# Turning the keys of all heads with DMAs, and eight orders an engine, in a 24-visit attention pipeline

**Profile.** How to read it: one execution, slowest core, us unless ns; L and a number is a source line. 1 busy time by engine, 2 the same in 40 slices (tenths; PEclk the granted TensorE clock), 3 DMA queues, 4 the chain that set the end, 5 groups by cost and what they waited for, 6 DMA issues and landing times.

```text
span 385.1 us, 10978 instructions
## 1 busy us (share of the span) xinstructions
PE 327.4 (85%) x3577; PEld 222.2 (58%) x3577; DVE 299.3 (78%) x1511; ACT 218.8 (57%) x484; POOL 165.2 (43%) x536
## 2 busy tenths in 40 slices
PE   1959967996489796999999999998898888888886
PEld 0914723482154364677777777776666566666665
DVE  4999999999964666878787878787889797886531
ACT  3145110133024364697878787877795958767552
POOL 5424322557512302627272626263546545351422
PEclk9988555568969898999999999999999999999999
DMA  5698200086001112121111111111111011111000
GB/s 143 181 256 236 72 1 2 5 224 231 0 1 27 29 29 31 29 30 29 29 31 29 31 29 30 29 32 27 30 30 25 6 30 29 29 31 27 18 17 31
DMA packets 36447, 20.43 MB, mean 53 GB/s; under 512 B 27898, under 2 KB 34910, under 8 KB 36264
## 3 DMA queue, kind: packets, MB, share of 16 engines
q1 hardware_dynamic: 36392, 19.75, 21.2%
HBM read 12.82 MB, written 0.62 MB: 35 GB/s over the span
## 4 chain that ended last, share of the span: by engine, by line
DVE 41%; PE 39%; ACT 7%; issue 5%; DMA 3%; POOL 3%; SPq 1%; ACTq 0%; DVEq 0%
PE ps L946 31%; DVE grow L1497 4%; DVE nmax L1800 4%; DVE top L1552 3%; DVE trow L1497 3%; DMA skw_r<-brief 3%; DVE beta L1531 2%; PE ps L1336 2%; PE ps L1271 2%; DVE den L1537 2%; DVE tfac L1545 2%; DVE lead L1519 2%; DVE late L1519 2%; DVE brief L1787 1%; ACT L795 1%
## 5 line engine op out<-in xcount | busy, mean ns | idle before, releaser
L1800 DVE TENSOR_REDUCE nmax<-ps 128x4 f32<-128x512 f32 x96 | 62.3, 685 | 29.0 <-PE ps L946 29.0
L778 ACT ACTIVATE skw_t<-ps 128x512 f32<-128x512 f32 x96 | 54.0, 595 | 7.2 <-PE ps L946 7.2
L448 POOL TENSOR_TENSOR root<-grow,half 32x1 f32<-32x1 f32 x64 | 34.8, 544 | 53.3 <-DVE grow L1497 52.9
L946 PE MATMUL ps<-skw_r 54*128 54x128 bf16 x768 | 46.3, 221 | 3.9 <-DMA skw_r<-brief 2.7
L946 PEld LDWEIGHTS ps<-skw_r 54*128 54x128 bf16 x768 | 29.3, 95 | 18.1 <-issue 12.3
L946 PE MATMUL ps<-mT_t,fc1w_t 128*128 128x256 f32 (+1 forms) x130 | 36.6, 381 | 1.4 <-ACT mT_t L824 0.9
L946 PE MATMUL ps<-fc2w,skw_r 128*128 128x144 f32 (+1 forms) x240 | 34.9, 292 | 0.5 <-ACT skw_r L842 0.5
L557 POOL TENSOR_TENSOR x<-x,skw_r 128x144 f32<-128x144 f32 x24 | 11.8, 491 | 53.7 <-DVE skw_r L1840 53.5
L946 PEld LDWEIGHTS ps<-fc2w,skw_r 128*128 128x128 f32 (+1 forms) x240 | 31.2, 190 | 3.7 <-issue 2.1
L562 POOL TENSOR_TENSOR rstd<-vare,nhalf 128x1 f32<-128x1 f32 x24 | 13.3, 553 | 42.5 <-DVE vare L1720 27.5
L946 PE MATMUL ps<-nmT,sel 64*128 64x128 bf16 x384 | 27.8, 218 | 0.0
(11 more groups left out here) (269 smaller groups left out, 855.7 us busy)
## 6 DMA issues: line engine op xcount, KB each, us to landing
gmod<-spread_mods SPq DMA_DIRECT2D x3, 1408.0 KB, 13.0
adaw_t<-in_ada SPq DMA_DIRECT2D x3, 432.0 KB
tails<-in_tail SPq DMA_DIRECT2D x3, 427.1 KB
skw_t<-in_skw SPq DMA_DIRECT2D x1, 1024.0 KB
fc1w_t<-in_fc SPq DMA_DIRECT2D x3, 320.0 KB
fc2w<-in_fc SPq DMA_DIRECT2D x3, 288.0 KB
skw_r<-brief SPq DMA_TRANSPOSE x48, 2.5
qkvw_t<-in_qkv SPq DMA_DIRECT2D x3, 216.0 KB
```

The costliest lines, as they stand in the source:

```text
L448: g.tensor_tensor(root[:, p, j:j + 1], grow[:, i % 4, 0:1], half[:], ALU.pow).then_inc(root_ready, 1)
L778: a.activation(prob[g].rearrange("p i t -> p (i t)"), ps[:, 2 + g % 2, :], ACT.Exp, scale=SCALE).then_inc(prob_ready, 1)
L946: return pe.matmul(o, lhsT, rhs, start=start, stop=stop, skip_group_check=True)
L1800: d.tensor_reduce(nmax[:, v % 2, first:first + 7:2], ps[:, 6 + g % 2, :].rearrange("p (i t) -> p i t", i=4), AX_X, ALU.max, negate=True).t ...
```

**Starting point.**

- time, median of 3 runs: 385.02 us (384.62 to 385.73)
- profiled execution: time, span: 386.86 us, 385.1 us
- TensorE busy (matmul): 327.4 us, 85% of the span
- VectorE busy: 299.3 us, 78%
- ScalarE busy: 218.8 us, 57%
- GpSimd busy: 165.2 us, 43%
- chain that ended last: DVE 41%, PE 39%, ACT 7%, issue 5%, DMA 3%, POOL 3%

**Task.**

```python
def block(x, c):                       # B, T, C = 8, 128, 144; H, HD = 16, 9
    shift_a, scale_a, gate_a, shift_m, scale_m, gate_m = split(silu(c) @ W_ada + b_ada, 6)
    h = norm(x) * (1 + scale_a) + shift_a
    q, k, v = heads(h @ W_qkv + b_qkv)           # block 3: q, k = rmsnorm(q), rmsnorm(k)
    a = softmax(q @ k.T / sqrt(HD)) @ v
    x = x + gate_a * (merge(a) @ W_proj + b_proj)
    h = norm(x) * (1 + scale_m) + shift_m
    return x + gate_m * (gelu(h @ W_fc1 + b_fc1) @ W_fc2 + b_fc2)
```

**Patch.** The TensorE transposes of the keys, their PSUM bank and `k_out` go. A third transposing DMA, issued ahead of the two others, turns the keys of heads 0 to 7. Every engine has eight orders of its slots in place of four: even and odd for the first slots, the last slots, the third block and the rest. The last two visits' MLP, which stood in straight code behind the loop, moves into the loop. `max_turn` moves one slot later; `q_out`, `attended` and `v_out` move to the end of the slot before. The filler matmuls (`stay_warm`) at the first visits change in number.

```diff
@@ SyncE, for each visit v
+                sp.dma_start_transpose(qkT[1][h][:, 0:4, :], heads_of(1, h, 0)).then_inc(keys_turned[h], 16)
                 for k in range(2):
                     sp.dma_start_transpose(qkT[k][h][:, 4:8, :], heads_of(k, h, 1)).then_inc(turned[h][k], 16)
@@ ScalarE, first(v, k)
-                    act.wait_ge((qT_full, kT_full)[k], v - 1)
+                    if k == 0:
+                        act.wait_ge(qT_full, v - 1)
+                    else:
+                        act.wait_ge(keys_turned[h], 16 * (v // 2))
@@ ScalarE
-            def k_out(v):
-                act.wait_ge(kT_full, v + 1)
-                if v >= 2:
-                    act.wait_ge(sT_full, 4 * (v - 2) + 4)
-                a.activation(qkT[1][v % 2][:, 0:4, :].rearrange("p k t -> p (k t)"), ps[:, 7, :].bitcast(BF16)[:, 0:4 * T],
-                             ACT.Copy).then_inc(kT_ready, 1)
@@ TensorE, parts_turn is now for the queries alone
+            def parts_turn(v):
+                o = refill(6, qT_ready, v + 1).bitcast(BF16)
+                pe.wait_ge(parts_ready, v + 1)
+                for pair in range(H // 4):
+                    i = pe.transpose(o[:, pair * T:(pair + 1) * T],
+                                     parts[0][v % 2][:, 2 * pair:2 * pair + 2, :].rearrange("p h d -> p (h d)"), identb[:])
+                i.then_inc(qT_full, 1)
@@ TensorE, scores(v, g)
                 if g == 0:
                     pe.wait_ge(qT_ready, v + 1)
-                    pe.wait_ge(kT_ready, v + 1)
+                    pe.wait_ge(keys_turned[v % 2], 16 * (v // 2 + 1))
@@ TensorE, odd slots of blocks 1 and 2, new order
+                else:
+                    pair_at(fc1, slot, 5, 1)
+                    visit_at(parts_turn, slot)
+                    visit_at(o_back, slot - 2)
+                    visit_at(max_turn, slot - 1)
+                    pair_at(fc1, slot, 5, 2)
+                    visit_at(h_turn, slot + 1, start=2)
+                    visit_at(o_turn, slot - 2)
+                    visit_at(scores, slot, 0)
+                    visit_at(scores_T, slot - 1, 0)
+                    visit_at(qkv, slot + 1, start=1)
+                    visit_at(scores, slot, 2)
+                    visit_at(proj, slot - 2)
+                    pair_at(fc2, slot, 5, 0)
+                    visit_at(pv, slot - 1, 0)
...
@@ VectorE, odd slots of blocks 1 and 2, new order
                     visit_at(next_input, slot + 2, start=2)
                     visit_at(maxima, slot, 0)
                     visit_at(maxima, slot, 1)
...
+                    visit_at(split, slot + 1, start=1)
+                    pair_at(mlp_out, slot, 5)
                     visit_at(max_out, slot)
                     pair_at(second_normal, slot, 3)
+                    visit_at(q_out, slot + 1)
+                    visit_at(attended, slot - 1)
@@ behind the loop, TensorE (the other engines alike)
-            last_turn(LAST)
-            last_tail_turn(LAST)
-            last_fc1_main(LAST)
-            last_fc1_tail(LAST)
...
```

More of the change, by code:

```diff
@@ L291, in program @@
         qT_full, qT_ready = sem("qT_full"), sem("qT_ready")
-        kT_full, kT_ready = sem("kT_full"), sem("kT_ready")
+        keys_turned = [sem(f"keys_turned{h}") for h in range(2)]
         turned = [[sem(f"{n}_half_turned{h}") for n in "qk"] for h in range(2)]
@@ L400, in visit_at, with pair_at @@
                 work(v, *args)
-        def pair_at(work, slot, lag, *args, stop=STEPS):
-            if mlp_step(slot, lag) is not None and mlp_step(slot, lag) < stop:
+        def pair_at(work, slot, lag, *args):
+            if mlp_step(slot, lag) is not None:
                 work(mlp_step(slot, lag), *args)
@@ L601, in _ @@
                 first_tail(v)
-            for slot in range(-2, VISITS + 2):
-                if (slot + 1) // B == 2 and slot % 2 == 0:
+            for slot in range(-2, VISITS + 4):
+                if slot < 2 and slot % 2 == 0:
+                    pair_at(second_half_tail, slot, 4, 0)
+                    pair_at(mlp_add, slot, 6)
+                    visit_at(first_deviation, slot + 2, start=2)
                     pair_at(second_half_tail, slot, 4, 1)
-                    pair_at(mlp_add, slot, 6, stop=PAIRS - 1)
+                    visit_at(first_tail, slot + 2, start=2)
@@ L606, in _ @@
                     visit_at(attention_add, slot - 2)
+                elif slot < 2 and slot % 2 == 1:
                     visit_at(first_deviation, slot + 2, start=2)
+                    visit_at(first_tail, slot + 2, start=2)
+                    visit_at(attention_add, slot - 2)
+                    pair_at(second_deviation, slot, 3)
+                elif slot >= VISITS - 1 and slot % 2 == 0:
+                    pair_at(second_half_tail, slot, 4, 0)
+                    visit_at(last_parts, slot - 3, start=LAST)
+                    visit_at(first_deviation, slot + 2, start=2)
+                    pair_at(second_half_tail, slot, 4, 1)
+                    visit_at(attention_add, slot - 2)
+                    visit_at(first_tail, slot + 2, start=2)
+                    visit_at(last_deviation, slot - 2, start=LAST)
+                    pair_at(mlp_add, slot, 6)
+                elif slot >= VISITS - 1 and slot % 2 == 1:
+                    visit_at(first_tail, slot + 2, start=2)
+                    visit_at(last_parts, slot - 3, start=LAST)
+                    visit_at(first_deviation, slot + 2, start=2)
+                    visit_at(attention_add, slot - 2)
+                    pair_at(second_deviation, slot, 3)
+                    visit_at(last_deviation, slot - 2, start=LAST)
+                elif (slot + 1) // B == 2 and slot % 2 == 0:
+                    pair_at(second_half_tail, slot, 4, 0)
+                    pair_at(second_half_tail, slot, 4, 1)
@@ L867, in _ @@
             first(0, 1)
-            for slot in range(-2, VISITS + 2):
-                if (slot + 1) // B == 2 and slot % 2 == 0:
+            for slot in range(-2, VISITS + 4):
+                if slot < 2 and slot % 2 == 0:
+                    pair_at(to_gelu, slot, 4)
                     visit_at(h_out, slot + 1, start=1)
-                    visit_at(v_out, slot, start=1)
-                    visit_at(k_out, slot)
+                    pair_at(h2_out, slot, 4)
+                    visit_at(first, slot + 1, 0, start=1)
+                    pair_at(gelu, slot, 4, 0)
+                    pair_at(gelu, slot, 4, 1)
@@ L873, in _ @@
                     visit_at(exps, slot - 1, 0)
+                    visit_at(first, slot + 1, 1, start=1)
+                    visit_at(exps, slot - 1, 1)
                     visit_at(o_T, slot - 2)
-                    visit_at(exps, slot - 1, 1)
-                    visit_at(squares, slot + 1, start=2 * B)
-                    pair_at(h2_out, slot, 4)
+                    visit_at(v_out, slot + 1, start=1)
                     visit_at(exps, slot - 1, 2)
                     visit_at(exps, slot - 1, 3)
+                    visit_at(o_out, slot - 1)
+                elif slot < 2 and slot % 2 == 1:
+                    visit_at(o_T, slot - 2)
+                    visit_at(h_out, slot + 1, start=1)
+                    visit_at(first, slot + 1, 0, start=1)
+                    visit_at(first, slot + 1, 1, start=1)
+                    visit_at(exps, slot - 1, 0)
+                    pair_at(gelu, slot, 5, 2)
+                    pair_at(to_exp, slot, 5)
+                    visit_at(exps, slot - 1, 1)
+                    visit_at(exps, slot - 1, 2)
+                    visit_at(exps, slot - 1, 3)
+                    visit_at(v_out, slot + 1, start=1)
+                    visit_at(o_out, slot - 1)
+                elif slot >= VISITS - 1 and slot % 2 == 0:
+                    visit_at(exps, slot - 1, 0)
+                    visit_at(h_out, slot + 1, start=1)
+                    visit_at(last_tail_out, slot - 4, start=LAST)
+                    visit_at(exps, slot - 1, 1)
+                    visit_at(o_T, slot - 2)
+                    visit_at(exps, slot - 1, 2)
+                    visit_at(exps, slot - 1, 3)
+                    visit_at(last_modulated, slot - 3, start=LAST)
+                    pair_at(h2_out, slot, 4)
+                    visit_at(o_out, slot - 1)
+                    pair_at(to_gelu, slot, 4)
+                    visit_at(last_gelu, slot - 4, 0, start=LAST)
+                    pair_at(gelu, slot, 4, 0)
+                    visit_at(last_gelu, slot - 4, 1, start=LAST)
+                    visit_at(last_gelu, slot - 4, 2, start=LAST)
+                    visit_at(v_out, slot + 1, start=1)
+                    visit_at(first, slot + 1, 0, start=1)
+                    pair_at(gelu, slot, 4, 1)
+                    visit_at(first, slot + 1, 1, start=1)
+                elif slot >= VISITS - 1 and slot % 2 == 1:
+                    visit_at(last_tail_out, slot - 4, start=LAST)
+                    visit_at(h_out, slot + 1, start=1)
```

(200 more changed lines are left out.)

230 lines of the change are left out of this document (91 added, 139 removed).

**Forecast.** TensorE was taken to bound the first two blocks, orders and waits between engines block 3. The sum was 385 - 5 - 4.5 - 2 + 1.5 = 375 us, range 367 to 382.

**Effect.** Run time went down by 3.0%.

The changed kernel took 375.18 us, median of 4 runs (371.56 to 375.92), against 385.38 us of the kernel before; the ratio is 0.970, with a 95% interval of 0.966 to 0.974. The profiled execution took 375.87 us, its span is 374.1 us: 11.0 us less than before.

What follows compares the result with a forecast made beforehand.

Steps and rivals of the forecast that it cites:

- Blocks 1 and 2: First two blocks: TensorE sets the pace; two visits fall from 18.9 to 18.3 us, about 5 us over 16 visits.
- Block 3: Third block: new orders, bank 7 and ScalarE freer, may win about 1.2 us per two visits, 4 to 5 total.
- The keys' DMA: Keys of heads 0 to 7 arrive about 2.6 us later, hidden except at the first two visits, charged 1.5 us.
- The end: End of the kernel, TensorE busy 14.04 of 18.50 us: last MLP moved into the loop, 2 us allowed.
- The other side: Every visit: 0.8 us of the keys' DMA stays uncovered, 24 visits lose 19 us, 397 us; chance of slower 0.08.

**Why the forecast was right, and where its sum was not.**

The forecast was 375 us and 375.18 us was measured, but the terms of its sum met the measured parts less well than the total. In what follows the traces are cut at each visit's multiplication by the attention gate on VectorE; a pair is two visits. The forecast took 5 us from blocks 1 and 2, 4.5 from block 3 and 2 from the end, and charged 1.5 at the start. The trace gives 1.4 us won at the start, 2.35 from the gate of visit 4 to that of visit 12, 3.80 from there to visit 20, which is nearly all of block 3, and 3.48 at the end. That errors of both signs leave the total right is luck.

The main cause is a change in two halves that pay only together. The new orders of the engines' lists gain only once the keys are out of PSUM bank 7 (PSUM is where TensorE writes its results, and the keys shared this bank with the scores and with the turn of the maxima, the small transpose that readies them for the exponentials); the DMA that turns the keys gains only under orders that give it time to land. Between the gates of visits 4 and 20 the kernel took 164.9 us before and 158.8 with the change. With the new orders kept and the keys turned on TensorE again, in two different places of its list, it took 166.2 and 167.8 us there, no better than before; the whole kernels took 381.99 and 384.53 us, and what they won was at the two ends. With the old orders kept and the keys turned by DMA it took 183.8 us, and 420.15 us in all. In this stretch each half alone loses; together they give 6.1 of the 11.0 us, and the other 4.9 come from the two ends.

**Blocks 1 and 2: 0.6 us for two visits, as TensorE is full, and about 5 us over the first 16 visits.** The step per pair is what was measured: 18.91 us became 18.33 (a quarter of 75.65 and of 73.30). The total was not: up to visit 4 little of it shows, and from there to the gate of visit 12 only four pairs run at the full pace, for 2.35 us. And TensorE's time is only about half of the reason. With the queries turned twice, so that TensorE had as many matmuls as before (991) while the keys still came by DMA, the four pairs took 1.10 us more, not 2.35. The other 1.25 us come with the new orders; what they are made of is not shown, since in the kernel before TensorE's matmuls have no wait in this stretch that the profile lists. The bank decides whether the new orders may keep them. With the keys on TensorE under these orders, the turn of the maxima waited 2.1 us there for the keys' copy, or, in the other place, the keys waited 3.1 us for the maxima; the four pairs took 2.16 and 3.13 us more than with the queries turned twice, which these waits account for.

**Block 3: the removed work itself bounds nothing, but new orders, with bank 7 and ScalarE freer, may take 1.2 us a pair.** The size was near (0.95 us a pair, 89.29 to 85.49 over four), and so was the first half: TensorE's work alone put back cost 0.1 us a pair. But the bank was the condition of the gain, and not a help beside it. The new orders with the keys on TensorE took 22.4 and 22.6 us a pair, as much as the 22.3 before; so the orders alone took nothing. What they remove is TensorE's wait for the multiplication by the gate, 6.4 us over four pairs before and none after. What they lost again with the keys in bank 7 is the wait there, 2.8 and 2.9 us: the chain of block 3 went through the keys' transposes (0.41 us) and copy (0.61 us) before the maxima could be turned; without the keys, the turn followed the maxima at once, and 1.05 us a pair were gone (89.67 against 85.49 over four). ScalarE was not full in either case (65.4 us busy of 89.7), and in that chain the copy began 0.03 us behind the transposes, so it mattered as a link in the chain, not as load. A kernel with the keys on TensorE in a bank of their own was not run, so the bank is told from the copy by the traces alone. The Trainium skill, in "TensorE: Matmul & The Clock Gate", Part 4 "PE-mode transpose", says that such a transpose puts out to PSUM, so that a copy has to follow. The trace agrees: before, the transposes' 24 copies took 594 ns each. The forecast priced the two at 0.30 and 0.594 us of two engines and named the freer bank only in passing.

**The keys' DMA: it lands 3.84 us after the split, the steady orders put enough work between, the first two visits can't hide it, 1.5 us.** The second part held: from 180 to 339 us no matmul waited for a DMA. At the first visit a wait is there, 1.82 us, but not for the keys of heads 0 to 7: their DMA is issued first and lands 2.51 us after its issue begins. What is late is the last of three DMAs, with the keys of heads 8 to 15, which landed 2.7 us later than the last of two before. And the start came out 1.4 us faster, so the sign of the term was wrong: the orders of the first slots were not counted. Without these orders the gate of visit 4 came at 181.65 us, against 180.06 with the change and 181.43 before, and the kernel took 378.18 us. How much of the start is order and how much is TensorE's clock is not settled. Before, the clock stood at half at 131 to 135 and at 148 to 152 us; with the change only at 130 to 134; in one kernel with the keys on TensorE not at all between 112 and 377 us, and its gate of visit 2 came 3.4 us sooner after the first input than with the change, while another with the keys on TensorE had a fall and gained 0.1.

**The end: 2 us.** 3.48 us were measured, from the gate of visit 20. Most of that doesn't hang on the keys: with them back on TensorE under the new orders it took 36.35 and 35.64 us, against 35.25 with the change and 38.73 before. Whether the merged MLP or the order of slot 23 gives it could not be told, since runs with either undone spread over 6 to 9 us.

**The other side: TensorE standing behind the keys' DMA in every visit, 397 us.** This is what the old orders made of the change, and worse: 420.15 us, with 14.6 us of matmul waits on the DMAs from visit 4 to 20. The mechanism was right in kind, but eight of the nine waits end with the last of the three DMAs and one with the keys' own, and the 0.8 us a visit was too little (183.8 against 164.9 us over 16 visits is 1.2): every DMA's issue took 1.2 us of the queue or more, so the third makes those behind it land later.

**What to carry to other kernels.**

Work that is moved from an engine to a DMA frees more than the engine's time: ask which buffer it held, who else wrote to that buffer, and whether the wait between them lay in the chain that sets the pace. A DMA in place of a 1 us detour through TensorE and a copy pays only if the orders leave room for its landing; made without them here, it cost 9%. When a change has two halves, put each back alone before one of them is given the credit, and put back the work alone (the same matmuls on other data) to tell load from a held buffer.

**What the runs showed of the hardware that was not expected.**

Turning DMAs of one size don't all land in the same time. The median landed 2.5 us after its issue began, in the kernel before as with the change, but 9 of the 48 of the kernel before took over 3 us, up to 4.70, and 13 of the 72 of the changed kernel, up to 4.40, nine of them the last of their three. So the 3.92 us at the first visit, and the 3.73 in block 2 with the old orders, are not a fixed price of a third DMA; its issue, 1.2 us of the queue at the least, is one. What makes a landing late is not shown.

A wait of TensorE may cost twice, but not each does. In the changed kernel the granted clock fell from 1.00 to the 1.2 GHz level at 130.4 us, after the 1.82 us wait for the DMA that ended at 128.5. The kernel with two DMAs and the keys behind the maxima's turn fell at 129.9, after a wait of 1.40 us; but the one with the queries turned twice didn't after 1.03 us, nor did the changed one after 1.34 us at 151, nor the one with old orders after 2.67 us at 194.6. The changed kernel's clock was back at 1.00 at 148 to 150, where the kernel before had its second fall. Windows of 2 us, first the changed kernel, then before:

```profile
128.00:130.00 2.00, 1.04 (x15) 0.77 (x16) 1.08 (x2) 0.63 (x2) 0.00 (x0) 1.00 0.64 129
130.00:132.00 2.00, 2.00 (x8) 0.86 (x6) 1.68 (x8) 0.00 (x0) 0.00 (x0) 0.60 0.33 66
132.00:134.00 2.00, 2.00 (x26) 1.03 (x24) 0.39 (x1) 0.92 (x2) 0.55 (x1) 0.55 0.00 0
148.00:150.00 2.00, 2.00 (x29) 1.11 (x27) 1.76 (x5) 1.42 (x4) 0.55 (x1) 1.00 0.85 78
```

```profile
148.00:150.00 2.00, 2.00 (x28) 1.54 (x25) 1.21 (x5) 1.11 (x3) 0.60 (x2) 0.56 1.01 69
150.00:152.00 2.00, 2.00 (x12) 0.94 (x11) 1.04 (x2) 1.36 (x3) 0.00 (x0) 0.58 0.25 45
```

In the kernel with old orders and keys by DMA, a pair of visits took 21.19 us at a clock of 1.00 and the next 23.19 at 0.93; of the 2.0 us between them 0.8 are longer waits (3.5 us against 2.7). The Trainium skill, in "TensorE: Matmul & The Clock Gate", section "HAM oscillation — how this bites in real kernels", tells of a kernel whose TensorE waits for DMAs and loses its clock each time. The trace agrees in part: here falls follow some such waits and not others, as the numbers above show.
